# First relational sum: one gather of eight replaced by messages made on the chip

**Profile.** One profiled execution on the slowest core, in us unless ns is written; L12 is line 12 of the kernel. 1 busy time (PEld: TensorE's weight loads), 2 busy tenths in 40 slices (PEclk: granted clock), 3 DMA queues, 4 the chain that ended last, 5 costly groups with the idle time before them and its releaser, 6 DMA issues. The chain is left out here.

```text
span 5568.5 us, 77284 instructions
## 1 busy us (share of the span) xinstructions
PE 3878.4 (70%) x20656; PEld 3111.8 (56%) x20656; DVE 2740.6 (49%) x9085; ACT 2314.7 (42%) x4851; POOL 3840.4 (69%) x3983
## 2 busy tenths in 40 slices
PE   3988888755333333777777876667676676988885
PEld 2666666734333333577777764656565663555554
DVE  4677777752232222433444455777777764332322
ACT  3655565210000000333333334666656536866662
POOL 6777777517777777577777755777777725777774
PEclk7888888677565655877778778999999978999997
DMA  5443443332121111422222216555555512222221
GB/s 133 118 117 110 116 115 113 100 133 79 52 55 52 53 53 51 143 60 60 61 60 61 60 55 184 158 160 159 159 158 158 158 27 72 60 60 60 60 58 41
DMA packets 404081, 521.01 MB, mean 94 GB/s; under 512 B 102664, under 2 KB 288436, under 8 KB 403276
## 3 DMA queue, kind: packets, MB, share of 16 engines
q0 software_dynamic: 126592, 262.15, 17.3%
q1 hardware_dynamic: 274380, 253.55, 15.1%
q10 hardware_dynamic: 2689, 0.36, 0.0%
HBM read 469.67 MB, written 46.01 MB: 93 GB/s over the span
## 5 line engine op out<-in xcount | busy, mean ns | idle before, releaser
L1861 POOL DMA_INDIRECT arena<-tab_x,idx_a x880 | 832.3, 946 | 314.5 <-issue 266.2
L1171 POOL DMA_INDIRECT arena<-tab_rel,idx_b x782 | 759.9, 972 | 393.8 <-issue 238.2
L770 POOL DMA_INDIRECT arena<-tab,idx_a x784 | 777.7, 992 | 244.9 <-issue 238.1
L529 POOL DMA_INDIRECT arena<-tab_rel,idx_b x782 | 742.9, 950 | 268.0 <-issue 224.9
L1267 POOL DMA_INDIRECT arena<-tab_h,idx_a x686 | 659.6, 961 | 268.8 <-issue 208.8
L1212 PE MATMUL PS<-arena,att 128*128 x1664 | 359.4, 405 | 593.8 <-DMA arena<-tab_rel,idx_b 578.1
L1212 PEld LDWEIGHTS PS<-arena,att 128*128 128x128 f32 x1664 | 336.0, 309 | 618.2 <-issue 618.2
L1189 DVE TENSOR_SCALAR att<-iota_row,drel,wgt 128x128 f32<-128x128 f32 x832 | 223.0, 369 | 692.5 <-PE PS L1212 692.3
L1358 PE MATMUL PS<-arena,H 128*128 128x512 f32 x1200 | 539.3, 604 | 11.4 <-ACT arena L1304 11.4
L628 DVE TENSOR_TENSOR arena<-arena,PS 128x128 f32 x832 | 240.4, 289 | 570.9 <-PE PS L591 489.1
L587 PE MATMUL PS<-arena,att 128*128 x1664 | 367.5, 361 | 203.1 <-POOLq L535 163.7
(11 more groups left out here) (404 smaller groups left out, 8320.7 us busy)
## 6 DMA issues: line engine op xcount, KB each, us to landing
arena<-pair_d SPq DMA_DIRECT2D x220, 256.0 KB
arena<-tab_u SPq DMA_DIRECT2D x880, 64.0 KB
arena<-drel_rows SPq DMA_DIRECT2D x104, 512.0 KB
tab_rel<-arena SPq DMA_DIRECT2D x50, 512.0 KB
arena<-tab_rel,idx_b POOLq DMA_INDIRECT x1564, 2.5
arena<-tab_x,idx_a POOLq DMA_INDIRECT x880
arena<-tab,idx_a POOLq DMA_INDIRECT x784
arena<-tab_h,idx_a POOLq DMA_INDIRECT x686
```

The source lines that it names most:

```text
L529: pool.indirect_dma_start(out=G[:, o:o + D], out_offset=None, in_=table, in_offset=bass.IndirectOffsetOnAxis(ap=idx_row[:, c:c + 1], axis= ...
L770: pool.indirect_dma_start(out=G[:, o:o + 136], out_offset=None, in_=tab0, in_offset=bass.IndirectOffsetOnAxis(ap=idx_src[:, 8 * s + k:8 * ...
L1171: pool.indirect_dma_start(out=G[:, o:o + D], out_offset=None, in_=table, in_offset=bass.IndirectOffsetOnAxis(ap=idx_row[:, c:c + 1], axis= ...
L1861: pool.indirect_dma_start(out=G[:, o:o + D], out_offset=None, in_=tab_x, in_offset=bass.IndirectOffsetOnAxis(ap=idx_pair[:, 4 * g + u:4 * ...
```

**Timings so far.**

- time, median of 3 runs: 5561.66 us (5557.28 to 5561.98)
- the profiled execution's own time: 5570.33 us
- its span: 5568.5 us
- TensorE matmul busy: 3878.4 us, 70%
- VectorE busy: 2740.6 us, 49%
- ScalarE busy: 2314.7 us, 42%
- GpSimd busy: 3840.4 us, 69%
- first relational sum: starts of its 782 gathers: 1225.0 to 2222.1 us
- TensorE's granted clock, 1600 to 2000 us / 4800 to 5000 us: 0.59 / 0.97 of full speed

**Reference program.**

```python
def _rel_graph_conv(x, src, dst, etypes, norm, comp, V, bias):
    W = jnp.einsum('rb,bio->rio', comp, V)        # 8 relation matrices, 128x128
    H = jnp.einsum('ni,rio->nro', x, W)
    m = H[src, etypes] * norm                     # one row of 128 for each edge
    agg = jax.ops.segment_sum(m, dst, num_segments=x.shape[0])
    return agg + bias
```

**Patch.** In the groups 28 to 95 (17 quads of four groups) GpSimd fetches seven columns of eight. The eighth columns of a quad, 512 edges, are made on the chip. ScalarE (17 node tiles) and VectorE (8) compare the edges' sources with the node numbers, which gives 25 selection matrices in a ring of eight. TensorE picks the rows with 25 products into one PSUM bank. VectorE multiplies the bank by the mask of each of the eight relations, TensorE multiplies the eight parts with the relation matrices as weights, ScalarE copies the result out, TensorE turns it, and ScalarE copies it into the ring. `PairPlan`, a small side task of the stage, moves from sets 40 and 44 to sets 18 and 22 and to other storage. The core of the diff:

```diff
-            RG, RM, GROUPS_N = 16, 4, -(-ST // 4)
+            RG, RM, NS, GROUPS_N, Q0, QUADS = 16, 4, 8, -(-ST // 4), 7, ST // 16
+            COUNT = QUADS - Q0
...
+            def gathers(g):
+                return 7 if 4 * Q0 <= g < 4 * QUADS else min(8, 2 * ST - 8 * g)
+            def chunks(s):
+                q, v = (s + 1) // 4 + 1 - Q0, (s + 1) % 4
+                return [(q, c) for c in range(*((0, 8), (8, 16), (16, NT), (0, 0))[v])] if 0 <= q < COUNT else []
+            def ends(s, v):
+                q = s // 4 + 1 - Q0
+                return s % 4 == v and 0 <= q < COUNT
             with nc.Block() as block:
...
+                    sp.dma_start(WR, rel_w[0]).then_inc(s_wr, 16)
+                    for q in range(COUNT):
+                        if q >= 2:
+                            sp.wait_ge(sel_act, NA * (q - 1))
+                            sp.wait_ge(sel_dve, ND * (q - 1))
+                            sp.wait_ge(part_done, q - 1)
+                        for dst, rows in ((SRC, "src"), (TYP, "etype")):
+                            rows = t[rows][0:16 * QUADS].rearrange("(q u v) e -> q u v e", u=4, v=4)
+                            sp.dma_start(dst[q % 2].rearrange("p (u e) -> p u e", u=4),
+                                         rows[Q0 + q, :, 3, P:2 * P].unsqueeze(0).to_broadcast([P, 4, P])
+                                         ).then_inc(s_src[q % 2], 16)
+                    sp.wait_ge(s_wr, 16)
...
+                    def distance(j):
+                        q, c = j // NA, ACT_TILES[j % NA]
+                        if j % NA == 0:
+                            act.wait_ge(s_src[q % 2], 32 * (q // 2 + 1))
+                        if j >= 2:
+                            act.wait_ge(sel_act, j - 1)
+                        nc.scalar.activation(DIST[j % 2], SRC[q % 2], ACT.Abs, bias=away[:, c:c + 1]
+                                             ).then_inc(dist_done, 1)
+                    def select(j):
+                        i = NT * (j // NA) + ACT_TILES[j % NA]
+                        act.wait_ge(dist_done, j + 1)
+                        if i >= NS:
+                            act.wait_ge(pick_done, i - NS + 1)
+                        nc.scalar.activation(SEL[i % NS], DIST[j % 2], ACT.Relu, bias=ones[:, 0:1], scale=-1.0
+                                             ).then_inc(sel_act, 1)
+                    def messages_out(q):
+                        act.wait_ge(message_done, q + 1)
+                        nc.scalar.copy(TURN, BANK).then_inc(out_done, 1)
+                    def messages_in(q):
+                        act.wait_ge(turn_done, q + 1)
+                        g = 4 * (Q0 + q)
+                        act.wait_ge(sum_done, g + 3 - RG + 7)
+                        o = (g % RG) * 1024
+                        nc.scalar.copy(G[:, o:o + 4096].rearrange("p (g k) -> p g k", g=4)[:, :, 7 * D:8 * D], v3(BANK)
+                                       ).then_inc(made, 1)
+                    plan.scalar_first(act)
                     aside.scalar(act)
                     plan.scalar(act)
+                    distance(0)
+                    for j in range(NA * COUNT + 5):
+                        if j + 1 < NA * COUNT:
+                            distance(j + 1)
+                        if j < NA * COUNT:
+                            select(j)
+                        if j >= NA + 2 and (j - 2) % NA == 0:
+                            messages_out((j - 2) // NA - 1)
+                        if j >= NA + 3 and (j - 3) % NA == 0:
+                            messages_in((j - 3) // NA - 1)
+                    plan.finish(act)
...
-                        for c in range(8 * g, min(8 * g + 8, 2 * ST)):
+                        for c in range(8 * g, 8 * g + gathers(g)):
...
+                    def select(q, c):
+                        i = NT * q + c
+                        if c == DVE_TILES[0]:
+                            dve.wait_ge(s_src[q % 2], 32 * (q // 2 + 1))
+                        if i >= NS:
+                            dve.wait_ge(pick_done, i - NS + 1)
+                        dve.tensor_scalar(SEL[i % NS], SRC[q % 2], node[:, c:c + 1], None, ALU.is_equal
+                                          ).then_inc(sel_dve, 1)
+                    def relation_parts(q):
+                        dve.wait_ge(s_src[q % 2], 32 * (q // 2 + 1))
+                        dve.wait_ge(pick_done, NT * (q + 1))
+                        for r in range(R_REL):
+                            ins = dve.scalar_tensor_tensor(PART[r], TYP[q % 2], float(r), BANK, ALU.is_equal, ALU.mult)
+                        ins.then_inc(part_done, 1)
                     for s in range(SETS):
                         if s in parts:
                             parts[s]()
+                        for q, c in chunks(s):
+                            if c in DVE_TILES:
+                                select(q, c)
                         m = M[s % RM]
                         if s >= RM:
                             dve.wait_ge(sum_done, s - RM + 1)
@@ -1189,10 +1300,42 @@
                             ins = dve.tensor_scalar(m[:, k * P:(k + 1) * P], iota_row[:], drel[:, c:c + 1],
                                                     wgt[:, c:c + 1], ALU.is_equal, ALU.mult)
                         ins.then_inc(m_done, 1)
+                        if ends(s, 2):
+                            relation_parts(s // 4 + 1 - Q0)
...
+                    def pick(q, c):
+                        i = NT * q + c
+                        if c in DVE_TILES:
+                            pe.wait_ge(sel_dve, ND * q + DVE_TILES.index(c) + 1)
+                        else:
+                            pe.wait_ge(sel_act, NA * q + ACT_TILES.index(c) + 1)
+                        if c == 0 and q:
+                            pe.wait_ge(made, q)
+                        nc.tensor.matmul(BANK, H[:, c * D:(c + 1) * D], SEL[i % NS], start=(c == 0),
+                                         stop=(c == NT - 1)).then_inc(pick_done, 1)
+                    def messages(q):
+                        if q == 0:
+                            pe.wait_ge(s_wr, 16)
+                        pe.wait_ge(part_done, q + 1)
+                        for r in range(R_REL):
+                            ins = nc.tensor.matmul(BANK, WR[:, r * D:(r + 1) * D], PART[r], start=(r == 0),
+                                                   stop=(r == R_REL - 1))
+                        ins.then_inc(message_done, 1)
+                    def turn(q):
+                        pe.wait_ge(out_done, q + 1)
+                        for u in range(4):
+                            ins = nc.tensor.transpose(BANK[:, u * P:(u + 1) * P], TURN[:, u * P:(u + 1) * P], ident[:])
+                        ins.then_inc(turn_done, 1)
                     pe.wait_ge(s_first, 16)
                     for b in range(7):
                         nc.tensor.matmul(PS[:, b * 512:(b + 1) * 512], ident[:], first, start=True, stop=True)
@@ -1200,11 +1343,15 @@
                     for s in range(SETS):
                         if s in parts:
                             parts[s]()
+                        if ends(s, 3):
+                            turn(s // 4 + 1 - Q0)
                         tiles = load_tiles(mybir.EngineType.PE, ntile, s * 4, NT - 1)
                         at = load_tiles(mybir.EngineType.PE, pos, s * 4, 4 * RG - 1)
                         pe.wait_ge(m_done, s + 1)
                         if s < GROUPS_N:
-                            pe.wait_ge(full[s % RG], 128 * (s // RG) + 16 * min(8, 2 * ST - 8 * s))
+                            if s % 4 == 0 and 0 <= s // 4 - Q0 < COUNT:
+                                pe.wait_ge(made, s // 4 - Q0 + 1)
+                            pe.wait_ge(full[s % RG], 16 * sum(gathers(g) for g in range(s % RG, s + 1, RG)))
                         for u, (n, e) in enumerate(zip(tiles, at)):
                             acc = PS[:, bass.ds(n * D, D)]
                             for g in range(2):
@@ -1213,6 +1360,10 @@
                                                        G[:, bass.ds(e * (2 * D) + g * D, D)],
                                                        start=False, stop=True, skip_group_check=True)
                         ins.then_inc(sum_done, 1)
+                        if ends(s, 2):
+                            messages(s // 4 + 1 - Q0)
+                        for q, c in chunks(s):
+                            pick(q, c)
...
-                return {40: keys, 44: counts}
+                return {18: keys, 22: counts}
```

More of the change, by code:

```diff
@@ L1149, in stage_sum @@
             first = A[:, 30208:30720]
+            o = RG * 1024
+            SEL = [A[:, o + 512 * i:o + 512 * (i + 1)] for i in range(NS)]
+            o += 512 * NS
+            SRC, TYP = ([A[:, o + 512 * (2 * j + i):o + 512 * (2 * j + i + 1)].bitcast(I32) for i in range(2)]
+                        for j in range(2))
+            o += 2048
```

(21 more changed lines are left out.)

**Estimate beforehand.** TensorE was to replace GpSimd's gathers as the bound: 17 x (46.3 - 40.2) = +104 us, less 7 for the first chunk and 37 for the last sets, sum +60; 5622 us, between 5585 and 5658.

**After the run.** The edit cost 2.4% of the run time.

The changed kernel takes 5697.19 us (5673.45 to 5701.52, 8 runs), beside 5558.41 us for the kernel before in the same runs: a ratio of 1.0241, 95% interval 1.0227 to 1.0255. It is 139 us slower. The profiled execution took 5677.24 us, so it is among the quicker ones of the kernel. The stage's last sum ends at 2352.9 us in it instead of 2240.6, which is 112 us later, and its span is 107 us longer: the loss arises in this stage alone.

The account below looks back on a forecast made before the run.

Parts of the forecast that it names:

- TensorE's own work: On TensorE, four sets: 25 picks 21.5, four sums 7.2, the turn 0.6, eight relation products 6.9; together 36.2 us.
- The waits: TensorE's idle in four sets: 3.6 us for masked multiplies, 0.9 for ScalarE's copy, 2.8 and 1.9 through VectorE's order.
- The clock: TensorE in four sets: 0.9 us added, since sums took 3.78 instead of 1.95 after an idle of 4.4 us.
- The light end: Sets 92 to 103 at the stage's end find their rows gathered: 26 us instead of about 63, so -37.
- the first picks: The first chunk made on the chip falls into TensorE's idle time: -7 us.
- The rival: VectorE runs far enough ahead that its waits vanish: four sets 40 us, time about 5515; any faster result had 0.13.

**Why the prediction had the direction right and the size wrong.**

The main cause of the 139 us: making one column of eight on the chip turned TensorE from an engine that idled six microseconds in every set into the bound. Before, GpSimd's gathers gave four sets every 40.2 us. Now TensorE needs 47.8 to 51.3 us for four sets, 17 times, and GpSimd, with 86 us less to do, waits 159.5 us for it. In this account picks are the products that fetch rows by a selection matrix, and M is the matrix that a sum multiplies by.

- **TensorE's own work, forecast at 36.2 us for four sets** (25 picks 21.5, four sums 7.2, turn 0.6, eight relation products 6.9), priced from the last sum of the program: right. With M made ahead of the selections four sets took 41.0 us at full clock; less its waits of 3.25, 0.7 and 0.4 us that leaves 36.6.
- **The waits, forecast at 3.6 for the masks, 0.9 for the copy, 1.9 and 2.8 for M:** right. The trace has 3.25, 0.7, 2.0 and 2.7. The two for M come from VectorE's order: it selects before it makes the same set's M, its selection waits for TensorE's last pick ahead of that sum (the last but one for the shorter wait), and then come about 0.5 us for the selection and 2.14 for M. Making M first removed both and took 163 us off, to 5534 us.
- **The clock, forecast at 0.9 us in four sets: this step failed.** The forecast took one fall, after one idle of 4.4 us, as the price of all waits. In the row that it read a sum took 3.78 us instead of 1.95, 1.8 more, and it added half of that with no reason given. With the waits filled by idle products four sets took 46.2 us at a granted clock of 1.00 and the kernel 5622 us; unfilled it was 49.6 us in one profile and 51.1 in another, at clocks of 0.90 to 0.96. So the clock costs 3.4 to 4.9 us in four sets. It falls not once but up to three times in four sets, at about 1.7 us each. 4.9 - 0.9 = 4.0 us, 17 times, is 68 of the 79 us by which 139 exceeds the forecast 60. The rest is within the sum of work and waits, forecast at 45.4 us against 46.2 with the waits filled.
- **The light end, forecast at -37 us since the last sets find their rows gathered, and -7 for the first picks, which fall into idle time:** the last 13 sets did run in 26.2 us, about 2.0 a set, where the gathers had allowed one every 10.1. Neither term was measured alone, but the sum that used them holds at full clock. With M first it gives 17 x (41.0 - 40.2) - 44 = -30 us, and that kernel came out 27 us under the one before.
- **The rival, in which VectorE runs far enough ahead and four sets take 40 us (5515 us):** did not occur, as the waits for M stood in every cycle. It was a real one: one reordering brings 41.0 us and 5534 us.

The main division by runs: filling TensorE's three longer waits without shortening any took off 75 us, the clock. Making M first took off 163 us, so the waits for M themselves are the other 88. Leaving the relation step out took off 210 us. It is the larger thing: it adds 6.9 us of products (eight of 0.86) and exposes a chain of masks, products, copy and turn.

The Trainium skill, "TensorE: Matmul & The Clock Gate", section "HAM oscillation — how this bites in real kernels", says that a kernel whose TensorE waits again and again between bursts can swing between the two clock levels, and advises an order of the loop that keeps it fed. The trace agrees: sums of 3.48 us behind a wait of 1.89 us where 2.05 is the full-rate time, and 1.95 us at a granted clock of 1.00 once the waits for M were gone. In that page's example the waits are for DMA and take some 3 to 5 us; here they are for VectorE, and waits of 1.9 to 3.3 us did it.

**What to carry to other kernels.**

Before work is moved from a bound engine to an idle one, add up the second engine's cycle, waits included, and compare it with the first one's: here 41.0 us in the best order tried stood against 40.2. Where one engine feeds another both long-lead and urgent work, issue the urgent item first; if TensorE consumes in the order sum, picks, VectorE has to produce M, then selections. When the sum lands close to TensorE's limit, price the clock by the whole cycle and its several short waits, not by one long one, and test it with filler products, which here took 75 us off.

**What the runs showed of the hardware.**

TensorE fell to the lower clock level (1.2 instead of 2.4 GHz) behind idle times of only 1.9 to 3.3 us: sums took up to 3.7 us instead of 1.95, and within one of them, from 1979.4 to 1981.9 us of the changed kernel, the granted clock was 0.54. Behind the same idle times other sums took 2.05 us. Products that nothing used, put into the idle times, held the clock at 1.00 and made the kernel 75 us faster. And one wait of 3.25 us in each cycle of 41.0 us left the granted clock at 1.00 (M made first), while with waits of 2.0, 2.7 and 3.25 us in each it was 0.90 to 0.96. The level is no function of the waits alone: with the relation step left out the same two waits gave cycles of 37.6 us at 0.91 and then, in the same execution, of 34.2 us at 1.00. So a kernel near this limit has a spread of its own: 5657.91 to 5709.86 us for the changed one, beside 5551.66 to 5563.43 for the kernel before in the same runs.
